# A quantised feed-forward layer by pairs of batches, in place of batch by batch

## The chip, the cores and the metric

The program runs on one core of a Trainium2 chip (trn2). The core has a matrix engine (TensorE, PE), a vector engine (VectorE, DVE), a scalar engine (ScalarE, ACT), a general engine (GpSimd, POOL) and SyncE (SP), which issues the transfers. Each works through its own instruction list in order and waits for the others by semaphores. The metric is the device time of one execution in microseconds; lower is better.

## What is computed

The reference is a decoder block of two layers over 32 batches of 256 tokens with 256 features. Each layer is a gated cross-attention on 77 context rows and a gated feed-forward layer. Layer 0's feed-forward layer is a mixture of experts, layer 1's is quantised. The change touches the latter alone:

```python
def act_quant(x):
    scale = 127.0 / jnp.clip(jnp.max(jnp.abs(x), axis=-1, keepdims=True), 1e-05)
    return jnp.clip(jnp.round(x * scale), -128, 127) / scale
...
h = bit_linear(x, w1)                     # quantised x, weights in -1, 0, 1; 256 -> 1024
h = depthwise_conv1d(h.transpose(0, 2, 1), conv_w, conv_b)   # 3 taps along the tokens
h = h.transpose(0, 2, 1)
h = jax.nn.silu(h)
return bit_linear(h, w2)                  # 1024 -> 256
...
x = x + jnp.tanh(g_ffn[1]) * _L1_ffn_ref(_layernorm(x, axis=-1), L1_ffn_w1, L1_ffn_conv_w, L1_ffn_conv_b, L1_ffn_w2)
```

## The kernel before

x stays in SBUF, 64 tiles of 128 tokens, two tiles a batch. The program has four stages one after the other: attention of layer 0, mixture of experts, attention of layer 1, and the quantised layer, whose code is between lines 1575 and 1930. Each engine's instructions there are written out by hand, in the order in which that engine runs them, as a `body(i, par)` for batch i that also holds work of batches i + 1 to i + 3; `slots` runs it for 32 batches, two turns to a loop iteration.

One batch goes this way:

1. VectorE, `stat`: mean and variance of both tiles (L1616, L1619, L1621).
2. GpSimd, `norm`: reciprocal deviation by a power (L1800), centring (L1803), product with the deviation (L1807), into `dxn`, of which there are two.
3. VectorE, `front`: largest magnitude of each token (L1628), its scale (L1630, L1632), and the way back (L1635).
4. ScalarE, `quant1`: product with the scale plus 1536 into float16, which rounds (L1754). GpSimd, `scaled`: takes 1536 away (L1815) and multiplies by the way back (L1818).
5. TensorE, `front`: four transposes into bank 0 (L1865). ScalarE, `high`: the part that the matrix engine's fast format holds (L1761); VectorE, `low`: the rest (L1639).
6. TensorE, `hidden`: for two of the eight channel blocks of 128 at a time, four matmuls each of 256 columns (L1877), into one of the banks 1 to 3, which the table `h_bank` assigns in turn.
7. The filter. ScalarE, `taps`: left tap of 255 elements into `left` (L1740), middle tap with bias into `cv` (L1741). VectorE, `taps`: right tap on top (L1647). GpSimd, `taps`: sum with `left`, two channel blocks at once (L1824). ScalarE, `silu`: four blocks at once (L1747).
8. TensorE, `turn_g`: 16 transposes into banks 4 to 7 (L1890). VectorE, `largest`: four maxima (L1653); `scales`: four instructions of two elements a partition (L1658 to L1663).
9. ScalarE, `quant2`: four times 512 elements into float16 (L1729). TensorE, `turn_q2`: 16 transposes (L1898) back into the banks 4 and 6; VectorE, `copy_q2` (L1669).
10. TensorE, `second`: two times nine matmuls into banks 5 and 7 (L1906, L1907). VectorE, `residual` (L1675). SyncE stores the batch.

The ring through the four banks 4 to 7 is closed by this wait of `turn_g`:

```python
            def turn_g(i, par):
                if early(i, 1):
                    pe.wait_ge(S("w2sum"), 1)
                else:
                    wait(pe, "y2", i)
```

so the next batch's values are transposed when the last residual has been added.

## Time and profile before

| | |
|---|---|
| median of 3 runs | 1951.06 us (1947.58 to 1951.95) |
| the profiled execution | 1953.57 us, its span 1951.7 us |
| busy, whole span | PE 1650.2 us (85%), DVE 1352.0 (69%), ACT 1064.7 (55%), POOL 903.7 (46%) |
| last stage | 1449 to 1951.7 us |

The profile counts an engine as busy while an instruction runs on it; issue, register work and waits are not. Instructions of one engine can overlap by a part of their latency, so that sixteen of 0.6 us mean can take less than their sum; the distance from start to start shows the real rate. A mean granted clock of 1.0 is 2.4 GHz.

### The profile page before, as it was taken

How to read it: one execution, taken by the hardware profiler on the slowest of the kernel's cores; microseconds unless marked ns; L12 is line 12 of the kernel's file. 1: busy time of each engine (PE TensorE's matmuls, PEld its weight loads, DVE VectorE, ACT ScalarE, POOL GpSimd, SP SyncE). 2: the span in 40 equal slices, each digit the busy share in tenths (PEclk: the TensorE clock that was granted, in tenths of full speed). 3: DMA queues.
4: the chain of work that ended last, by engine and by line, in shares of the span. 5: the costliest groups of instructions: out<-in, count | busy, mean ns of one | idle time of the engine just before them, and what ended most of it. 6: DMA issues, size and time to landing. Idle time of an engine off the chain costs nothing.

```text
span 1951.7 us, 46979 instructions
## 1 busy us (share of the span) xinstructions
PE 1650.2 (85%) x15607; PEld 1374.4 (70%) x15608; DVE 1352.0 (69%) x3435; ACT 1064.7 (55%) x1888; POOL 903.7 (46%) x1136
## 2 busy tenths in 40 slices
PE   5999999998298879999949999999967777777776
PEld 4777777776298877888837777777746677667666
DVE  4677777775875554555557877887736888888886
ACT  2565656565132223333324555555528888888876
POOL 2443344332077776000065555555316666666663
PEclk8999999999599989999969999999967888888888
DMA  5122212220034424555421111111000000000000
GB/s 164 57 79 59 76 56 76 59 84 2 0 128 129 150 85 147 158 156 157 148 77 42 47 46 42 49 49 49 12 1 10 18 16 16 21 16 16 21 16 22
DMA packets 123136, 124.85 MB, mean 64 GB/s; under 512 B 12096, under 2 KB 112448, under 8 KB 123072
## 3 DMA queue, kind: packets, MB, share of 16 engines
q1 hardware_dynamic: 110784, 90.42, 15.5%
q0 software_dynamic: 12288, 33.57, 5.3%
q8 instruction: 41, 0.67, 0.1%
q14 instruction: 23, 0.19, 0.0%
HBM read 61.03 MB, written 62.91 MB: 64 GB/s over the span
## 4 chain that ended last, share of the span: by engine, by line
PE 53%; POOL 18%; issue 14%; ACT 7%; DVE 6%; DMA 1%; POOLq 1%; SPq 0%; ACTq 0%; DVEq 0%
PE psum L515 7%; PE psum L1472 7%; PE psum L524 6%; POOL slot_x L1208 6%; PE psum L560 6%; ACT prob L715 5%; PE psum L464 5%; POOL cv L1824 5%; PE psum L537 3%; PE psum L451 3%; PE psum L1487 3%; PE psum L482 3%; PE psum L1453 2%; POOL xq L1818 2%; POOL xq L1815 2%
## 5 line engine op out<-in xcount | busy, mean ns | idle before, releaser
L715 ACT ACTIVATE prob<-psum 77x2048 f32<-77x2048 f32 x128 | 239.9, 1874 | 131.6 <-PE psum L515 131.6
L864 DVE TENSOR_REDUCE mx<-psum 128x8 f32<-128x616 f32 x256 | 204.4, 798 | 98.2 <-PE psum L482 95.4
L1824 POOL TENSOR_TENSOR cv<-cv,left 128x512 f32<-128x512 f32 x128 | 163.0, 1274 | 152.7 <-DVE cv L1647 152.7
L981 POOL TENSOR_TENSOR rstd<-var,half_neg 128x2 f32<-128x2 f32 x64 | 45.5, 711 | 267.0 <-DVE var L810 266.9
L1741 ACT ACTIVATE cv<-psum,cb,cw 128x256 f32<-128x256 f32 x256 | 154.7, 604 | 0.0
L998 POOL TENSOR_TENSOR kBh<-kTh,cst 128x308 fp32r<-128x308 f32 x128 | 87.0, 699 | 144.5 <-ACT kTh L682 61.9
L1472 PE MATMUL psum<-w_gu,xeT 128*128 x576 | 152.2, 387 | 0.0
L1208 POOL DMA_INDIRECT slot_x<-xb,sidx x128 | 130.2, 1017 | 45.2 <-issue 44.8
L1028 POOL DMA_INDIRECT yg<-slot_y,idx x128 | 126.3, 986 | 34.4 <-issue 34.2
L1877 PE MATMUL psum<-xqh,w1q 128*128 128x256 f32 x512 | 132.2, 346 | 5.0 <-DVE xql L1639 5.0
L1647 DVE SCALAR_TENSOR_TENSOR cv<-psum,cw,cv 128x255 f32<-128x255 f32 x256 | 111.5, 477 | 33.8 <-ACT cv L1741 33.2
L1740 ACT ACTIVATE left<-psum,cw 128x255 f32<-128x255 f32 x256 | 129.4, 505 | 6.2 <-PE psum L1877 5.8
L1547 DVE TENSOR_TENSOR he<-ge,psum 128x128 f32<-128x128 f32 x144 | 41.5, 288 | 130.4 <-ACT ge L1538 130.4
L1865 PE MATMUL psum<-cst,xq 128*128 128x128 f32 x128 | 30.9, 385 | 117.9 <-POOL xq L1818 117.9
L524 PE MATMUL psum<-prob,vt 77*32 77x256 f32 x2048 | 125.8, 387 | 5.1 <-ACT prob L715 3.8
L1472 PEld LDWEIGHTS psum<-w_gu,xeT 128*128 128x128 f32 x576 | 106.9, 191 | 24.1 <-issue 10.9
L1729 ACT ACTIVATE q<-psum,bsc 128x512 f16<-128x512 f32 x128 | 81.1, 692 | 77.9 <-DVE bsc L1662 77.9
L1877 PE MATMUL psum<-xql,w1q 128*128 128x256 f32 x512 | 121.7, 326 | 0.0
L482 PE MATMUL psum<-kBh,qh 64*128 64x308 f32 x512 | 105.7, 409 | 17.2 <-DVE mx L864 11.7
L1538 ACT ACTIVATE ge<-psum 128x128 f32<-128x128 f32 x144 | 39.9, 277 | 143.1 <-PE psum L1472 143.1
L722 ACT ACTIVATE oR<-psum 128x512 f32<-128x512 f32 x128 | 76.4, 597 | 66.8 <-PE psum L524 66.8
L1865 PEld LDWEIGHTS psum<-cst,xq 128*128 128x128 f32 x128 | 19.3, 188 | 125.7 <-POOL xq L1818 71.4
(236 smaller groups left out, 4981.6 us busy)
## 6 DMA issues: line engine op xcount, KB each, us to landing
slot_x<-zeros SPq DMA_DIRECT2D x32, 576.0 KB, 4.5
xe<-slot_x SPq DMA_DIRECT2D x144, 128.0 KB, 2.0
slot_y<-ye SPq DMA_DIRECT2D x144, 128.0 KB, 1.7
x<-in_x SPq DMA_DIRECT2D x32, 256.0 KB, 3.0
out<-x SPq DMA_DIRECT2D x32, 256.0 KB, 2.1
ctx<-in_ctxT SPq DMA_DIRECT2D x32, 154.0 KB, 3.6
slot_x<-xb,sidx POOLq DMA_INDIRECT x128, 2.4
...
```

Source lines behind the costliest of these rows:

```text
L482: mm = pe.matmul(pair[:, 512 * g:512 * g + 4 * CTX], qh[par][rows, hf, t * P:(t + 1) * P], kBh[par][rows, hf].rearrange("p s k -> p (s k)" ...
L515: mm = pe.matmul(banks[j][0:CTX, r * SEQ:(r + 1) * SEQ], w_, m_, start=n == 0, stop=n == 3)
L524: mm = pe.matmul(banks[r // 2][32 * c:32 * (c + 1), r % 2 * SEQ:(r % 2 + 1) * SEQ], vt[0:CTX, par, 4 * r + c, :], prob[0:CTX, 4 * r + c, : ...
L715: act.activation(prob[0:CTX, HH * hf:HH * (hf + 1), :].rearrange("p h n -> p (h n)"), row_banks[0:CTX, :], ACT.Exp, scale=DK ** -0.5).then ...
L864: dve.tensor_reduce(mx[:, t, :].rearrange("p (g s r) -> p g s r", g=2, s=2)[:, :, :, 2 * hf:2 * hf + 2], pair.rearrange("p (g c) -> p g c" ...
L1028: pool.indirect_dma_start(yg[par][:, n, :], None, slot_y[:], bass.IndirectOffsetOnAxis(ap=idx[par][:, n:n + 1], axis=0)).then_inc(S(f"yg{p ...
L1208: pool.indirect_dma_start(slot_x[:], bass.IndirectOffsetOnAxis(ap=sidx[r][:, n:n + 1], axis=0), xb[r][:, t, :], None).then_inc(S(f"sent{r} ...
L1472: mm = pe.matmul(bk(r % 2, 1)[:, 0:2 * INTER], xeT[r % 2][:, k, :], weights_of(w_gu[:, k], register), start=k == 0, stop=k == 1)
L1740: act.activation(left[:, c, 1:SEQ], hb[:, 0:SEQ - 1], ACT.Copy, scale=cw[:, c, 0:1])
L1741: act.activation(cv[par][:, c, :], hb, ACT.Identity, scale=cw[:, c, 1:2], bias=cb[:, c:c + 1]).then_inc(S("mid"), 1)
L1824: pool.tensor_tensor(c, c, left[:, 2 * b:2 * b + 2, :], ALU.add).then_inc(S("conv"), 1)
L1877: mm = pe.matmul(banks[h_bank[par][b]][:, c % 2 * SEQ:(c % 2 + 1) * SEQ], w1q[:, k, c * P:(c + 1) * P], part_[par][:, k, :], start=n == 0 ...
```

## The change

Everything in the last stage goes by pairs of batches: 16 turns in place of 32.

- The filter and its input are wide. `hidden(i, c)` computes one channel block of both batches by four matmuls of 512 columns, into bank 1 or 2 in turn. Left and right tap are 2 x 255 elements in one instruction, the middle tap 512, the sum with `left` 512 (one block of two batches in place of two blocks of one), `silu` two blocks of two batches (1024).
- Centring and quantising are merged. GpSimd centres only (`centre`); the maximum is taken of the centred rows, in one instruction for the pair, and multiplied by the reciprocal deviation afterwards (two new instructions of four elements a partition); the quantisation's scale holds the deviation.
- Banks. Bank 3, once of the filter, takes the second half of a batch: transposes of the quantised values, twice, each followed by its copy, and then the output of both tiles. Banks 4 to 7 hold the transposed filter output alone and come free after the second quantisation. The high and low parts of the input have one buffer for a pair, once two for a batch; `q2` and `q2T` have two.
- The order of all engines is written anew. `pair_turns` runs `body` with a lead of 3 or 4 turns.

On VectorE a turn i now runs: right tap 5 of pair i + 1, statistics of pair i + 4, copy of batch 0's first tile, low part of batch 0 of pair i + 2, tap 6, copy of its second tile, tap 7, low part of batch 1, maxima and scales of batch 1, token maxima of pair i + 4, taps 0 and 1 of pair i + 2, residual of batch 0, token scales, tap 2, copy, tap 3, first half of the maxima of batch 0 of pair i + 1, copy, second half, scales, tap 4, residual of batch 1.

The diff, cut to its core:

```diff
-        dxn = [fb(f"dxn{i}", [P, TPB, D]) for i in (0, 1)]
-        am = fb("am", [P, TPB])
-        asc, ainv = ([fb(f"{n}{i}", [P, TPB]) for i in (0, 1)] for n in ("asc", "ainv"))
-        q1 = fb("q1", [P, TPB, D], F16)
-        xq = fb("xq", [P, TPB, D])
-        xqh, xql = ([fb(f"{n}{i}", [P, 2, SEQ], F32R) for i in (0, 1)] for n in ("xqh", "xql"))
-        left = fb("left", [P, HC, SEQ])
-        cv = [fb(f"cv{i}", [P, HC, SEQ]) for i in (0, 1)]
+        dxc = fb("dxc", [P, TPP, D])
+        am, asc = (fb(n, [P, TPP]) for n in ("am", "asc"))
+        ainv = [fb(f"ainv{i}", [P, TPP]) for i in (0, 1)]
+        q1 = fb("q1", [P, TPP, D], F16)
+        xq = fb("xq", [P, TPP, D])
+        xqh, xql = (fb(n, [P, 2, PAIR, SEQ], F32R) for n in ("xqh", "xql"))
+        left = fb("left", [P, HC, PAIR, SEQ])
+        cv = [fb(f"cv{i}", [P, HC, PAIR, SEQ]) for i in (0, 1)]
-        q2 = fb("q2", [P, TPB, HID], F16)
-        q2T = fb("q2T", [P, TPB, HC, P], F16)
-        h_bank = ((1, 2, 3, 1), (2, 3, 1, 2))
+        q2 = [fb(f"q2_{b}", [P, TPB, HID], F16) for b in range(PAIR)]
+        q2T = [fb(f"q2T_{b}", [P, TPB, HC, P], F16) for b in range(PAIR)]
...
+        def h_bank(c):
+            return banks[1 + c % 2].rearrange("p (b n) -> p b n", b=PAIR)
+        def g_bank(t, h):
+            return banks[4 + 2 * t + h]
...
+        def pair_turns(eng, body, lead):
+            for i in range(-lead, 0):
+                body(i, i % 2)
+            slots(eng, TURNS, body, tail=3)
+        def have(i):
+            return not isinstance(i, int) or 0 <= i < TURNS
...
+            def token_max(i):
+                wait(dve, "centred", 2 * i + 2)
+                dve.tensor_reduce(am[:], dxc[:], AX.X, ALU.max, apply_absolute_value=True).then_inc(S("am"), 1)
+            def token_scales(i, par):
+                wait(dve, ("rstd", FFN), i + 1)
+                wait(dve, "am", 4 * i + 1)
+                dve.tensor_tensor(am[:], am[:], drstd[:], ALU.mult).then_inc(S("am"), 1)
+                wait(dve, "am", 4 * i + 2)
+                dve.tensor_scalar(am[:], am[:], 1e-5, 1.0 / 127.0, ALU.max, ALU.mult).then_inc(S("am"), 1)
+                wait(dve, "am", 4 * i + 3)
+                if not early(i, 2):
+                    wait(dve, "xq", 2 * (i - 1))
+                dve.tensor_scalar(ainv[par][:], am[:], wback[:, 0:1], None, ALU.mult)
+                dve.reciprocal(asc[:], am[:]).then_inc(S("am"), 1)
+                wait(dve, "am", 4 * i + 4)
+                dve.tensor_tensor(asc[:], asc[:], drstd[:], ALU.mult).then_inc(S("asc"), 1)
...
+            def tap(i, par, c):
+                wait(dve, "mid", 8 * i + c + 1)
+                dve.scalar_tensor_tensor(cv[par][:, c, :, 0:SEQ - 1], h_bank(c)[:, :, 1:SEQ], cw[:, c, 2:3],
+                                         cv[par][:, c, :, 0:SEQ - 1], ALU.mult, ALU.add).then_inc(S("tap"), 1)
...
+                if have(i + 1):
+                    tap(i + 1, 1 - par, 5)
+                if have(i + 4):
+                    stat(i + 4)
+                if have(i):
+                    copy_q2(i, 0, 0)
+                if have(i + 2):
+                    low(i + 2, 0)
+                if have(i + 1):
+                    tap(i + 1, 1 - par, 6)
+                if have(i):
+                    copy_q2(i, 0, 1)
...
+            pair_turns(dve, body, 4)
...
+            def taps(i, par, c):
+                wait(act, "h_mm", 8 * i + c + 1)
+                if not early(i, 1):
+                    wait(act, "conv", 8 * (i - 1) + c + 1)
+                if c == 0 and not early(i, 2):
                     wait(act, "gT_mm", 4 * (i - 1))
+                act.activation(left[:, c, :, 1:SEQ], h_bank(c)[:, :, 0:SEQ - 1], ACT.Copy, scale=cw[:, c, 0:1])
+                act.activation(cv[par][:, c, :, :], h_bank(c), ACT.Identity, scale=cw[:, c, 1:2],
+                               bias=cb[:, c:c + 1]).then_inc(S("mid"), 1)
...
+            def rsqrt(i):
                 wait(pool, ("var", FFN), i + 1)
                 if not early(i, 1):
+                    wait(pool, "asc", i)
+                pool.tensor_tensor(drstd[:], dvar[:], repeat(half_neg[:, 0:1], [[0, TPP]]), ALU.pow).then_inc(S(("rstd", FFN)), 1)
+            def centre(i, b):
+                wait(pool, ("mv", FFN), 4 * i + 4)
+                if not early(i, 1):
+                    wait(pool, "q1", 2 * (i - 1) + b + 1)
+                pool.tensor_tensor(dxc[:, of_pair(b), :], x[:, two_tiles(i, b), :],
+                                   repeat(dmv[:, TPB * b, 0:1], [[2, TPB], [0, D]]), ALU.subtract).then_inc(S("centred"), 1)
+            def scaled(i, par, b):
+                wait(pool, "q1", 2 * i + b + 1)
+                if not early(i, 1):
+                    wait(pool, "xqT_mm", 2 * (i - 1) + b + 1)
+                o = xq[:, of_pair(b), :]
+                pool.tensor_tensor(o, q1[:, of_pair(b), :], repeat(offset[:], [[0, TPB], [0, D]]),
+                                   ALU.subtract).then_inc(S("whole"), 1)
+                wait(pool, "whole", 2 * i + b + 1)
+                pool.tensor_tensor(o, o, repeat(ainv[par][:, of_pair(b)], [[1, TPB], [0, D]]), ALU.mult).then_inc(S("xq"), 1)
...
+            def conv(i, par, c):
+                wait(pool, "tap", 8 * i + c + 1)
+                o = cv[par][:, c, :, :].rearrange("p b n -> p (b n)")
+                pool.tensor_tensor(o, o, left[:, c, :, :].rearrange("p b n -> p (b n)"), ALU.add).then_inc(S("conv"), 1)
...
+            def hidden(i, c):
+                if c == 0:
+                    wait(pe, "xql", 2 * i + 2)
+                wait(pe, "tap", 8 * i + c - 1)
+                for n, part_ in enumerate((xqh, xql)):
+                    for k in range(2):
+                        mm = pe.matmul(banks[1 + c % 2][:], w1q[:, k, c * P:(c + 1) * P],
+                                       part_[:, k, :, :].rearrange("p b n -> p (b n)"),
+                                       start=n == 0 and k == 0, stop=n == 1 and k == 1)
                 mm.then_inc(S("h_mm"), 1)
...
+                if have(i + 2):
+                    turn_x(i + 2, 1)
+                if have(i):
+                    turn_g(i, par, 1, 0)
+                    turn_g(i, par, 1, 1)
+                if have(i + 2):
+                    hidden(i + 2, 0)
+                    hidden(i + 2, 1)
+                if have(i):
+                    second(i, 0)
...
+            pair_turns(pe, body, 3)
```

How the order moves, at two places. First VectorE, in the loop, from the low part of the input to the residual; before:

```order
L1621 TENSOR_SCALAR dvar<-dmv 128x2
L1639 TENSOR_TENSOR xql0<-psum,xqh0 128x512
L1669 COPY q2T<-psum 128x1024 x2
L180 REGISTER_ALU
L1647 SCALAR_TENSOR_TENSOR cv1<-psum,cw,cv1 128x255 x2
L1675 ISA
L1675 SCALAR_TENSOR_TENSOR x<-psum,binv,x 128x256
```

and in the changed kernel (`xql` is the low part, `q2T` the copy of the second quantisation's transposes, `cv` the filter's sums):

```order
L1693 COPY q2T_0<-psum 128x1024
L180 ISA
L1667 TENSOR_TENSOR xql<-psum,xqh 128x2x256
L180 REGISTER_ALU
L1672 SCALAR_TENSOR_TENSOR cv1<-psum,cw,cv1 128x2x255
L180 REGISTER_ALU
L1693 COPY q2T_0<-psum 128x1024
```

The two copies of a batch stood side by side and now have a low part and a right tap between them; the tap is one instruction where two stood.

Second TensorE, in the loop, from the transposes of the quantised input (`xq`) to those of the second quantisation (`q2`); before:

```order
L1865 MATMUL psum<-cst,xq 128x128 x4
L180 REGISTER_ALU
L1877 MATMUL psum<-xqh1,w1q 128x256 x2
L1877 MATMUL psum<-xql1,w1q 128x256 x2
L1877 MATMUL psum<-xqh1,w1q 128x256 x2
L1877 MATMUL psum<-xql1,w1q 128x256 x2
L1898 MATMUL psum<-ident16,q2 128x128 x16
```

and in the changed kernel, from the transposes of `q2` on (`cst,cv` are the transposes of the filter's output):

```order
L1941 MATMUL psum<-ident16,q2_1 128x128 x8
L180 ISA
L1929 MATMUL psum<-cst,cv1 128x128 x8
L180 REGISTER_ALU
L1919 MATMUL psum<-xqh,w1q 128x512 x2
L1919 MATMUL psum<-xql,w1q 128x512 x2
L1941 MATMUL psum<-ident16,q2_1 128x128 x8
L180 REGISTER_ALU
L1929 MATMUL psum<-cst,cv1 128x128 x8
```

The sixteen transposes of `q2` are split in two, with those of the next pair's filter output and one channel block of the pair after it between them.

## Rows read from the trace of the kernel before

**Rows 1.** Windows: span; busy us and count of PE, PEld, DVE, ACT, POOL; clock; DMA

```profile
1500.00:1890.00 390.00, 292.53 (x2257) 272.01 (x2258) 333.30 (x821) 322.05 (x656) 260.88 (x239) 0.84 0.05 18
1449.00:1952.00 503.00, 365.73 (x2760) 336.72 (x2760) 403.09 (x998) 394.43 (x801) 316.25 (x288) 0.82 0.05 17
```

**Rows 2.** Waits of the last stage: waiter <- awaited; us, times, longest

```profile
PE psum L1865 <- POOL xq L1818: 117.9, 32, 6.6
ACT q L1729 <- DVE bsc L1662: 77.9, 32, 4.1
```

**Rows 3.** Timeline of VectorE: start, us, instruction; first and last batch's maxima

```profile
1482.14 2.47 DVE L1653 TENSOR_REDUCE bm<-psum 128x1 f32<-128x512 f32 x4
...
1938.97 2.48 DVE L1653 TENSOR_REDUCE bm<-psum 128x1 f32<-128x512 f32 x4 [0.75 <-PE psum L1890]
```

**Rows 4.** Timeline of VectorE in the steady part

```profile
1663.77 1.04 DVE L1658 SCALAR_TENSOR_TENSOR bm<-bm 128x2 f32<-128x2 f32 x1
...
1665.26 0.87 DVE L1647 SCALAR_TENSOR_TENSOR cv<-psum,cw,cv 128x255 f32<-128x255 f32 x2
1666.04 0.74 DVE L1616 BATCH_NORM_STATS2 dst_<-x 128x6 f32 x2
...
1678.38 0.16 DVE L1658 SCALAR_TENSOR_TENSOR bm<-bm 128x2 f32<-128x2 f32 x1
```

**Rows 5.** Groups by line, VectorE: busy us, mean ns | idle before

```profile
L864 DVE TENSOR_REDUCE mx<-psum 128x8 f32<-128x616 f32 x256 | 204.4, 798 | 98.2 <-PE psum L482 95.4
L1647 DVE SCALAR_TENSOR_TENSOR cv<-psum,cw,cv 128x255 f32<-128x255 f32 x256 | 111.5, 477 | 33.8 <-ACT cv L1741 33.2
L1653 DVE TENSOR_REDUCE bm<-psum 128x1 f32<-128x512 f32 x128 | 79.2, 682 | 0.7 <-PE psum L1890 0.7
L1658 DVE SCALAR_TENSOR_TENSOR bm<-bm 128x2 f32<-128x2 f32 x32 | 27.3, 852 | 1.1
L1621 DVE TENSOR_SCALAR dvar<-dmv 128x2 f32<-128x2 f32 x32 | 12.2, 381 | 1.1
```

**Rows 6.** ScalarE: groups by line, then its timeline (left, middle, left tap)

```profile
L1741 ACT ACTIVATE cv<-psum,cb,cw 128x256 f32<-128x256 f32 x256 | 154.7, 604 | 0.0
L1729 ACT ACTIVATE q<-psum,bsc 128x512 f16<-128x512 f32 x128 | 81.1, 692 | 77.9 <-DVE bsc L1662 77.9
L1754 ACT ACTIVATE q<-dxn,asc 128x256 f16<-128x256 f32 x64 | 29.2, 507 | 16.1 <-DVE asc L1632 15.9
...
1653.49 0.50 ACT L1740 ACTIVATE left<-psum,cw 128x255 f32<-128x255 f32 x1
1653.85 0.60 ACT L1741 ACTIVATE cv<-psum,cb,cw 128x256 f32<-128x256 f32 x1
1654.30 0.51 ACT L1740 ACTIVATE left<-psum,cw 128x255 f32<-128x255 f32 x1
```

**Rows 7.** GpSimd: groups by line, then one row of its timeline

```profile
L1824 POOL TENSOR_TENSOR cv<-cv,left 128x512 f32<-128x512 f32 x128 | 163.0, 1274 | 152.7 <-DVE cv L1647 152.7
L1807 POOL TENSOR_TENSOR dxn<-dxn,drstd 128x512 f32<-128x512 f32 x32 | 33.3, 1040 | 2.9
...
1663.76 1.04 POOL L1818 TENSOR_TENSOR xq<-xq,ainv 128x512 f32<-128x512 f32 x1
```

**Rows 8.** Timeline of TensorE: slow and fast matmuls, transposes, the pause

```profile
1651.20 0.63 PE L1877 MATMUL psum<-xql,w1q 128*128 128x256 f32 x2
1651.63 0.63 PE L1877 MATMUL psum<-xqh,w1q 128*128 128x256 f32 x2
...
1657.79 0.40 PE L1877 MATMUL psum<-xqh,w1q 128*128 128x256 f32 x2
1658.03 0.40 PE L1877 MATMUL psum<-xql,w1q 128*128 128x256 f32 x2
...
1659.28 1.96 PE L1890 MATMUL psum<-cst,cv 128*128 128x128 f32 x16
1664.93 1.11 PE L1865 MATMUL psum<-cst,xq 128*128 128x128 f32 x4 [3.69 <-POOL xq L1818]
```

466 lines of the change are left out of this document (217 added, 249 removed).

## The prediction

> **What bounds the kernel now.** I read the windows first, then the waits, then each engine's rows. The change touches only the last stage (layer 1's quantised feed-forward layer), which fills 1449 to 1952 us [rows 1]. In its steady part VectorE is busy 333.3 of 390 us (85%), ScalarE 322.1 (83%), TensorE 292.5 (75%), GpSimd 260.9 (67%). No engine is full: 15% of VectorE's time is lost, and it is the fullest. The waits say where the ring is: ScalarE waits 77.9 us for the scale of the second quantisation, TensorE 117.9 us for the quantised input [rows 2]. Batch 0's first maximum starts at 1482.14 and batch 31's at 1938.97 [rows 3]: 456.83 / 31 = 14.74 us for a batch, 29.47 for two. Ahead of it lie 33 us of filling, behind it 13 us.
>
> So the stage is 33 + 31 x 14.74 + 13 us, and the question is what takes the place of 29.47 us per pair, how much longer filling gets, and how much longer draining.
>
> **VectorE, per pair.** Now: 85.5% of 29.47 = 25.2 us busy, 4.3 not.
> - Third filter tap: sixteen instructions of 255 elements become eight of 510. Two of them take 1666.04 - 1665.26 = 0.78 us start to start, 0.39 each [rows 4], though one lasts 477 ns [rows 5]. Price of width: maxima of 616 and 512 elements take 798 and 682 ns [rows 5], 1.1 ns an element, so 255 more are 0.27 us: 0.66 each. Bounds: no cost of width gives 0.39, none shared gives 0.78; the slope comes from neighbours in kind, so I take it. 16 x 0.39 - 8 x 0.66 = 1.0 us saved.
> - Statistics: four bn_stats and four bn_aggr stay, one variance, one wait and its memset go: about 0.5 us, of which the variance alone is 0.38 [rows 5].
> - First quantisation: two reductions of 512 become one of 1024 (0.1 us saved by the same slope), and six small instructions become five, two of them new products with the reciprocal deviation: 0.4 us saved, one instruction of the variance's size [rows 5].
> - Maxima, scales, copies, low parts, residuals stay, in number and size.
>
> That is 25.2 - 2.0 = 23.2 us. Against it stands a stall. The first instruction of the scales (two elements) takes 0.16 us at 1678.38 but 1.04 us at 1663.77, and there it ends with GpSimd's product of 1663.76 [rows 4, 7]; its mean is 852 ns [rows 5]. It reads two SBUF tensors, and so do both new products. Each can wait from nothing to a whole filter sum of 1.27 us [rows 7]; with GpSimd at 67% now and 68% after, the first is nearest to this row (0.69 us more than bare), the second follows it closely and I take 0.3: +1.0. Sum 24.2 us busy, bounds 23.2 and 25.7.
>
> The Trainium skill (SBUF — State Buffer, "SBUF: two separate sides") calls this pair of ports an exclusive lock held for the whole instruction, taken by a VectorE instruction with two SBUF inputs too. The rows of the scales agree (1.04 against 0.16 us); it speaks against this change, which adds two such instructions. That is rival C below.
>
> **ScalarE, per pair.** 322.1 / 390 x 29.47 = 24.3 us busy. A left tap and a middle tap take 1653.85 - 1653.49 = 0.36 and 1654.30 - 1653.85 = 0.45 us start to start [rows 6], sixteen pairs 12.9 us. Quantising 512 and 256 elements takes 692 and 507 ns [rows 6]: 0.18 us for 256 more. Eight wide pairs: 8 x (0.54 + 0.63) = 9.4. Left: 20.8 us.
>
> **GpSimd, per pair.** 260.9 / 390 x 29.47 = 19.7 us. Two products of centred rows by the deviation (1040 ns each) and one power go, the filter sums stay eight of 512 elements [rows 7]. Left: about 17 us.
>
> **TensorE, per pair.** 22.1 us busy at a mean granted clock of 0.84 [rows 1]. At 2.4 GHz two filter-input matmuls of 256 columns start 0.24 us apart (1657.79 to 1658.03), at 1.2 GHz 0.43 us [rows 8]. Sixty-four of 256 (7.7 us) become 32 of 512 (at most 7.7): saving 0 to 0.5. It was at 1.2 GHz after its pause of 3.7 us for the quantised input [rows 8]; in the new order that transpose no longer stands behind all other work, and by the walk below no pause exceeds 2 us. Left: 19 to 22 us.
>
> VectorE is the bound, by 3.4 us over ScalarE. Does the order let it run? I laid the above prices along the new order of a turn, VectorE without a pause. The filter works on two banks now: TensorE (1.0 us), ScalarE (1.2), VectorE (0.7), about 3 us a cycle, eight filters on two banks 12 us at least, inside 24. Maxima banks: transposes 0.95 each, maxima 1.25, scales to 1.5, quantising 2.3: 7.5 us a batch, 15 a pair. Output bank: transposes 0.7 and copy 0.7, twice, second matrix 2.0, residual 0.9: 7 us a batch. All fit, since the order puts work of another pair in every gap. The tight places have 0.5 to 0.9 us to spare: the low part of the second batch (tap 5 frees filter 7, which frees the single high buffer, then transposes, copy), and the third filter tap 2, which trails taps 0 and 1 by one trip through TensorE and ScalarE. If TensorE is at 1.2 GHz there, each loses about 0.6 us. I add 0.7 us for these and keep 0.6 us of gaps between small instructions: 24.2 + 0.6 + 0.7 = **25.5 us a turn**; bounds 24.0 (no stall, no wait) and 27.5 (full stalls, each tight place late).
>
> **Filling and draining.** Now the first maximum comes 33 us after the start. For a pair: statistics +0.6, second centring +1.1, wider reduction +0.5, the second batch's scaling behind the first's +2, its transposes, high and low +2; the eight filters cost two banks in turn 1.7 us each instead of the 0.8 of a narrow pair, +7. TensorE's order also puts four filters of pair 1 ahead of pair 0's first transposes. +14: first maximum at 1496. Then 15 turns to the last pair's first maximum: 12 full ones (306 us); two without statistics and first quantisation (VectorE 20, ScalarE about 20, so 21.5 each, 43 us); one without new filters (16.5 us: maxima banks 15). Behind the last first maximum came 13 us; now there are the second maximum with a copy (3), scales, quantising four blocks (3), transposes and maxima of the second batch (3.5), scales, quantising, transposes, copies, second matrix, residual, store (11.5): 21 us.
>
> 1496 + 306 + 43 + 16.5 + 21 = 1882.5 us of span. The profiled execution was 1953.57 us, 1.9 above its span and 2.5 above the median of the runs (1951.06): 1882.5 + 1.9 - 2.5 = **1882 us**, 3.5% less.
>
> **Rivals.**
> A. As forecast, the turn between 24.0 and 27.5 us. Each us of a turn is worth 13 us in all: 12 to 14 turns. So 1862 to 1908. Chance 0.71.
>
> B. VectorE stays the bound, but the ordered walk slips: four or more of its thirty waits are late by 0.5 to 1 us each turn because the ring of two filter banks leaves nothing to overlap. For it: now 4.3 us of 29.47 are such losses, in an order that was also written out by hand. Against: those came from one wait for the scale (ScalarE idle 77.9 us [rows 2]), which the new order fills with another pair's filters. Turn 28.5 us: 1882 + 13 x 3 = 1921. Chance 0.14.
>
> C. The stall grows: every small VectorE instruction that the lock can hold (eleven a turn) waits a full filter sum, since GpSimd's sums now come back to back. 11 x 1.27 = 14.0 us in place of 2 x 0.69 for the scales and the 1.0 added: the turn is 25.5 + 11.6 = 37.1 us, the total 1882 + 13 x 11.6 = 2033. That is the skill's rule at its worst (the page named above). For it: the rows of the scales. Against: four small ones behind the first run bare today, the lock catches one in a group. Chance 0.02.
>
> D. TensorE falls to 1.2 GHz and stays. For it: it was there after each pause, mean clock 0.84. Its turn would be 32 x 0.43 = 13.7, 36 second-matrix instructions at 0.21 = 7.7, 72 transposes at 1.96 / 16 = 0.12 = 8.8 [rows 8]: 30.2 us plus handovers, 31.5. Total 1882 + 13 x 6 = 1960, slower than before. It decides from a turn of 30.8 us: (1951 - 1882) / 13 = 5.3 above mine. Against: in this stage it came back to 2.4 GHz in every batch, and the longest pauses go. The Trainium skill (TensorE: Matmul & The Clock Gate, "HAM oscillation — how this bites in real kernels") says repeated pauses between bursts keep throttling it; the fall after 3.7 us here agrees, and by that rule shorter pauses could cost too. Chance 0.05.
>
> E. Shorter than 1862: width costs less than its slope and no product stalls (turn 23.5): 1856. Chance 0.08.
>
> **The numbers.** A, with E's upper edge and the lower part of B, gives 1862 to 1915: it leaves out E (0.08), half of B (0.07) and C and D (0.07), a little over 0.2, so I put the ends at 1858 and 1918. What a measurement of this kernel can tell from no change is about 0.2%, 4 us. Faster: A, B and E, 0.93, less 0.02 for mishaps in between that meet the old time. Faster 0.91, same 0.02, slower 0.07.
>
> **What would show it.** In the new profile: third taps of 510 elements at about 0.74 us mean; left and middle taps about 0.69 and 0.79; no product of centred rows; distance of the same maxima from turn to turn 25.5 us; VectorE busy 90% or more and named as bound, ScalarE about 82%; granted clock above 0.84; first maximum near 1496. Wrong if VectorE's share is below 85% (then the order waits: rival B), if the small products average over 0.9 us (C), or if the clock lies under 0.7 (D).

## The result and the profile after

| | before | after |
|---|---|---|
| median of the runs | 1949.32 us (1946.23 to 1951.95, 4 runs) | 1877.07 us (1873.92 to 1883.86, 4 runs) |
| the profiled execution | 1953.57 us, span 1951.7 | 1875.47 us, span 1873.7 |
| busy, whole span | PE 1650.2 us (85%), DVE 1352.0 (69%), ACT 1064.7 (55%), POOL 903.7 (46%) | PE 1600.4 us (85%), DVE 1325.4 (71%), ACT 1014.2 (54%), POOL 861.7 (46%) |

The ratio is 0.963, with an interval of 0.961 to 0.966. 1882 us was forecast.

The windows of the kernel after, columns as in [rows 1]; the first is the steady part and answers to the first of [rows 1], the last is the filling:

```profile
1500.00:1790.00 290.00, 227.46 (x1647) 178.26 (x1644) 280.10 (x592) 254.89 (x408) 204.66 (x179) 0.99 0.06 21
1449.00:1500.00 51.00, 25.68 (x82) 17.49 (x83) 33.17 (x73) 29.54 (x47) 35.11 (x33) 0.63 0.00 1
```

VectorE went from 85% to 97% busy, ScalarE from 83% to 88%, TensorE from 75% to 78%, GpSimd from 67% to 71%. The granted clock went from 0.84 to 0.99: from 1500 to 1790 us TensorE is at 2.4 GHz but for two stretches of some 3.5 us, which are shown below; its mean is 0.63 while the stage fills and 0.83 from 1845 to 1865 us. Now the waits of VectorE itself from 1500 to 1790 us (waiter <- awaited: us in all, times, longest), and the largest waits of the others from 1500 to 1800 us:

```profile
DVE x L1700 <- PE psum L1950: 2.0, 2, 1.0
DVE bm L1678 <- PE psum L1929: 1.2, 2, 0.6
DVE xql L1667 <- ACT xqh L1798: 0.7, 1, 0.7
```

```profile
POOL cv L1866 <- DVE cv L1672: 58.7, 37, 2.8
PE psum L1919 <- DVE cv L1672: 42.7, 25, 2.3
ACT left L1777 <- PE psum L1919: 32.1, 43, 2.5
```

VectorE waits 3.9 us in 290, and the others wait for its right tap. The 77.9 and 117.9 us of [rows 2] are gone from the top. The timeline of VectorE gives the length of a turn: maxima of the second batch, one turn apart, and the last rows of the stage.

```profile
1609.04 2.47 DVE L1678 TENSOR_REDUCE bm<-psum 128x1 f32<-128x512 f32 x4
...
1633.12 2.47 DVE L1678 TENSOR_REDUCE bm<-psum 128x1 f32<-128x512 f32 x4
...
1803.95 2.47 DVE L1678 TENSOR_REDUCE bm<-psum 128x1 f32<-128x512 f32 x4
...
1851.34 1.29 DVE L1678 TENSOR_REDUCE bm<-psum 128x1 f32<-128x512 f32 x2 [1.63 <-PE psum L1929]
```

The same maxima of the first pair start at 1510.93, those of pair 12 at 1803.95: 293.0 us for 12 turns, **24.4 us a turn**, where a pair took 29.47. That is a mean of two kinds of turn. Ten of the twelve have a granted clock of 1.00 and take 24.1 us in the mean; the other two, from 1583.18 and from 1730.07, take 25.8 us. The windows of one slow and one undisturbed turn:

```profile
1583.18:1609.04 25.86, 20.58 (x140) 16.25 (x140) 23.79 (x52) 21.36 (x36) 17.34 (x16) 0.93 0.06 21
1633.12:1657.35 24.23, 19.06 (x140) 14.92 (x140) 23.80 (x51) 21.35 (x36) 17.17 (x16) 1.00 0.06 22
```

VectorE has the same work in both. What differs shows in the timelines of TensorE and then of VectorE, in the slow turn:

```profile
1591.09 1.04 PE L1929 MATMUL psum<-cst,cv 128*128 128x128 f32 x8
1594.40 0.73 PE L1919 MATMUL psum<-xqh,w1q 128*128 128x512 f32 x2 [2.27 <-DVE cv L1672]
...
1596.01 1.91 PE L1929 MATMUL psum<-cst,cv 128*128 128x128 f32 x8
...
1597.96 1.29 DVE L1678 TENSOR_REDUCE bm<-psum 128x1 f32<-128x512 f32 x2 [0.57 <-PE psum L1929]
```

TensorE pauses 2.27 us, the clock falls to 1.2 GHz from about 1595.9 to 1599.4 us, eight transposes take 1.91 us where they took 1.04, and VectorE, which does not wait here in the other turns, waits 0.57 us for them and, at 1601.61, 0.99 us for the second matrix. The same happens behind the pause that ends at 1741.20. These two turns hold 3.1 of VectorE's 3.9 us of waits. A pause of 2.24 to 2.28 us stands at the same place in the undisturbed turns too; why the clock fell behind two of them, the runs do not show.

The first maximum of all starts at 1499.22 and the last pair's first at 1851.34; from there to the end it is 22.4 us.

Of the 5.05 us won per pair, VectorE's busy time gave 1.6 (25.2 us before; 97% of 24.42, so 23.6, after), its idle time 3.4 (4.3 before, 0.8 after). The groups of VectorE over the last stage, columns as in [rows 5]:

```profile
L1672 DVE SCALAR_TENSOR_TENSOR cv<-psum,cw,cv 128x510 f32<-128x510 f32 x128 | 93.7, 742 | 15.2 <-ACT cv L1778 14.1
L1654 DVE TENSOR_TENSOR am<-am,drstd 128x4 f32<-128x4 f32 x16 | 16.6, 1039 | 0.2
L1660 DVE TENSOR_SCALAR ainv<-am,wback 128x4 f32<-128x4 f32 x16 | 15.8, 986 | 1.0
L1656 DVE TENSOR_SCALAR am<-am 128x4 f32<-128x4 f32 x16 | 15.3, 958 | 0.5
L1684 DVE SCALAR_TENSOR_TENSOR bm<-bm 128x2 f32<-128x2 f32 x32 | 13.2, 413 | 1.1
L1663 DVE TENSOR_TENSOR asc<-asc,drstd 128x4 f32<-128x4 f32 x16 | 4.3, 267 | 0.5
```

The tap lasts 742 ns. Three instructions of four elements a partition last about 1 us each, which is no work: they wait for GpSimd. That is seen where the timelines of the two engines are laid side by side, VectorE first, GpSimd below:

```profile
1614.89 0.87 DVE L1700 SCALAR_TENSOR_TENSOR x<-psum,binv,x 128x256 f32 x2
1615.67 1.27 DVE L1654 TENSOR_TENSOR am<-am,drstd 128x4 f32<-128x4 f32 x1
1616.98 0.97 DVE L1656 TENSOR_SCALAR am<-am 128x4 f32<-128x4 f32 x1
1618.09 0.98 DVE L1660 TENSOR_SCALAR ainv<-am,wback 128x4 f32<-128x4 f32 x1
1618.98 0.17 DVE L1661 RECIPROCAL asc<-am 128x4 f32<-128x4 f32 x1
1619.18 0.16 DVE L1663 TENSOR_TENSOR asc<-asc,drstd 128x4 f32<-128x4 f32 x1
1619.28 0.75 DVE L1672 SCALAR_TENSOR_TENSOR cv<-psum,cw,cv 128x510 f32<-128x510 f32 x1
```

```profile
1614.40 2.53 POOL L1866 TENSOR_TENSOR cv<-cv,left 128x512 f32<-128x512 f32 x2 [2.40 <-DVE cv L1672]
1616.88 1.04 POOL L1858 TENSOR_TENSOR xq<-q,offset 128x512 f32<-128x512 f16 x1
1618.00 1.04 POOL L1861 TENSOR_TENSOR xq<-xq,ainv 128x512 f32<-128x512 f32 x1
```

GpSimd's instructions end at 1616.93, 1617.92 and 1619.04; the three small ones end at 1616.94, 1617.95 and 1619.07. While the stage fills and GpSimd is idle, at 1452.04, the same three take 0.16, 0.17 and 0.23 us.

### The profile page after: what moved, and what is told of

The parts are those of the page before. It is cut to its first block, busy times and chain, and to the rows that moved or that the text cites. A ratio compares the mean times of both kernels' runs of the same rounds, so it can differ in the third digit from the quotient of the medians.

```text
span 1873.7 us, 45237 instructions
## 1 busy us (share of the span) xinstructions
PE 1600.4 (85%) x15095; PEld 1281.7 (68%) x15096; DVE 1325.4 (71%) x3243; ACT 1014.2 (54%) x1632; POOL 861.7 (46%) x1088
## 4 chain that ended last, share of the span: by engine, by line
PE 59%; ACT 13%; DVE 12%; POOL 8%; issue 7%; DMA 1%; SPq 0%; ACTq 0%; DVEq 0%; POOLq 0%
PE psum L515 7%; PE psum L1472 7%; PE psum L524 7%; POOL slot_x L1208 6%; PE psum L560 6%; ACT prob L715 5%; PE psum L464 5%; PE psum L451 3%; PE psum L1487 3%; PE psum L537 3%; PE psum L1919 3%; PE psum L482 3%; ACT q L1767 2%; PE psum L1453 2%; DVE mx L864 2%
## 5 line engine op out<-in xcount | busy, mean ns | idle before, releaser
L1919 PE MATMUL psum<-xqh,w1q 128*128 128x512 f32 x256 | 94.0, 450 | 57.2 <-DVE cv L1672 50.0
L1472 PEld LDWEIGHTS psum<-w_gu,xeT 128*128 128x128 f32 x576 | 107.6, 192 | 24.3 <-issue 11.0
L1777 ACT ACTIVATE left<-psum,cw 128x510 f32<-128x510 f32 x128 | 89.1, 696 | 46.0 <-PE psum L1919 40.9
L482 PEld LDWEIGHTS psum<-kBh,qh 64*128 64x128 f32 x512 | 48.5, 186 | 83.0 <-issue 57.1
L1672 DVE SCALAR_TENSOR_TENSOR cv<-psum,cw,cv 128x510 f32<-128x510 f32 x128 | 93.7, 742 | 15.2 <-ACT cv L1778 14.1
L1778 ACT ACTIVATE cv<-psum,cb,cw 128x512 f32<-128x512 f32 x128 | 100.9, 789 | 0.0
L524 PEld LDWEIGHTS psum<-prob,vt 77*32 77x32 f32 x2048 | 61.0, 112 | 52.9 <-ACT prob L715 15.2
L1919 PEld LDWEIGHTS psum<-xqh,w1q 128*128 128x128 f32 x256 | 42.9, 199 | 77.7 <-DVE cv L1672 63.9
```

Source lines behind the costliest of these rows:

```text
L482: mm = pe.matmul(pair[:, 512 * g:512 * g + 4 * CTX], qh[par][rows, hf, t * P:(t + 1) * P], kBh[par][rows, hf].rearrange("p s k -> p (s k)" ...
L524: mm = pe.matmul(banks[r // 2][32 * c:32 * (c + 1), r % 2 * SEQ:(r % 2 + 1) * SEQ], vt[0:CTX, par, 4 * r + c, :], prob[0:CTX, 4 * r + c, : ...
L1472: mm = pe.matmul(bk(r % 2, 1)[:, 0:2 * INTER], xeT[r % 2][:, k, :], weights_of(w_gu[:, k], register), start=k == 0, stop=k == 1)
L1778: act.activation(cv[par][:, c, :, :], h_bank(c), ACT.Identity, scale=cw[:, c, 1:2], bias=cb[:, c:c + 1]).then_inc(S("mid"), 1)
L1919: mm = pe.matmul(banks[1 + c % 2][:], w1q[:, k, c * P:(c + 1) * P], part_[:, k, :, :].rearrange("p b n -> p (b n)"), start=n == 0 and k == ...
```

## The experiments

Each is the changed kernel with one edit. Two theories ran through them. One: the turn is VectorE's list, so what lengthens that list costs 12 to 14 turns of it, and what shortens another engine's work gives nothing. The other: an order written so tightly waits everywhere, and the turn is set by trips between engines. "Against the change" is the difference of the medians, 1877.07 us being the change's.

| run | median us | against the change | turn us | turns with a lower clock | the other turns, us |
|---|---|---|---|---|---|
| the change | 1877.07 | | 24.4 | 2 | 24.1 |
| e1_scales_early | 1869.83 | -7 | 23.9 | 8 | 23.3 |
| e2_narrow_right | 1891.11 | +14 | 25.3 | 5 | 24.8 |
| e3_merge_undone | 1886.18 | +9 | 24.7 | 7 | 24.5 |
| e4_narrow_mm | 1878.47 | +1 | 24.4 | 2 | 24.2 |
| e5_narrow_act | 1900.48 | +23 | 25.7 | 11 | 25.0 |
| e6_closed_ring | 2023.64 | +147 | 33.9 | 12 | |
| e7_scales_next_turn | 1874.46 | -3 | 24.0 | 12 | |
| e8_both_narrow | 1913.40 | +36 | 26.7 | 12 | |
| e9_copy_first | 1865.43 | -12 | 23.7 | 0 | 23.7 |
| e10_short_silu | 1879.71 | +3 | 24.7 | 5 | 24.1 |

The turn is the mean distance of the second batch's maxima over the 12 turns from pair 0 on; the expectations take 24.2 us for the changed kernel's, which is 24.4. The last two columns go by the mean granted clock of each turn: below 1.00, or 1.00. They come from one profiled execution of each kernel, so the number of such turns is a fact of that execution and not a mean. The kernel before had medians of 1947.69 to 1949.40 us beside these runs, and single runs of the change lie between 1873.92 and 1883.86 us: e4, e7 and e10 can't be told from the change.

### The stalled small instructions, moved

```diff
                 if have(i + 4):
                     token_max(i + 4)
+                    token_scales(i + 4, par)
...
-                if have(i + 4):
-                    token_scales(i + 4, par)
                 if have(i + 2):
                     tap(i + 2, par, 2)
```

> One step is moved: the five small instructions of the token scales stand directly behind the token maxima, where GpSimd waits for the first right tap, not behind the residual, where GpSimd has filter sums to do. Theory (VectorE is the bound, and in the changed kernel the scales lose about 3 us a turn to GpSimd, since the product of 128x4 takes 1039 ns, and the next two 958 and 986 ns, against 0.16 to 0.23 bare): the three fall below 0.3 us in the mean, the turn falls from 24.2 by 2 to 2.7 us until ScalarE (21.5 us of work a turn) binds, and the total by 25 to 35 us, to about 1847. Rival (the turn is set by the ring of waits between the engines, and VectorE merely fills it): the three get short, but the turn stays at 24.2 and the total within 4 us, since other waits take over.

Measured: 1869.83 us (1867.89 to 1871.02), ratio 0.960 (0.958 to 0.962). The stall went (262, 220 and 282 ns in the mean) and the time hardly did: 7 us, where the theory said 25 to 35 and the rival at most 4. Its timeline of VectorE, GpSimd being idle from 1635.9 to 1639.4:

```profile
1637.69 0.16 DVE L1654 TENSOR_TENSOR am<-am,drstd 128x4 f32<-128x4 f32 x1
1637.89 0.17 DVE L1656 TENSOR_SCALAR am<-am 128x4 f32<-128x4 f32 x1
1638.09 0.23 DVE L1660 TENSOR_SCALAR ainv<-am,wback 128x4 f32<-128x4 f32 x1
...
1641.98 0.75 DVE L1672 SCALAR_TENSOR_TENSOR cv<-psum,cw,cv 128x510 f32<-128x510 f32 x1 [1.25 <-ACT cv L1777]
```

and its windows and waits:

```profile
1500.00:1790.00 290.00, 239.68 (x1668) 188.20 (x1667) 258.19 (x600) 257.44 (x410) 206.30 (x182) 0.94 0.06 21
```

```profile
DVE cv L1672 <- ACT cv L1777: 19.7, 15, 2.2
```

VectorE is busy 89% where it was 97%, and its tap 2 now waits 1.25 us and more. Tap 2 needs the bank that tap 0 freed, filled again by TensorE and worked on by ScalarE; the stalled scales stood exactly in that trip and covered it. This wait stands at a granted clock of 1.00 (1638 to 1642 us), so it is not a matter of the clock. Over the twelve turns VectorE's busy time fell by 2.1 us a turn (23.5 to 21.4), and the turn by 0.5. The clock has a share in that: in the four turns at 2.4 GHz the turn is 23.3 us, 0.8 less than the change's 24.1, but in the other eight the clock fell behind the same pause of TensorE, and those take 24.3. So most of the stall stood in the shadow of the trip, and part of what was won went with the clock.

The next two runs give the scales a place that does not uncover the trip.

```diff
                 if have(i + 1):
                     tap(i + 1, 1 - par, 5)
+                if have(i + 3):
+                    token_scales(i + 3, 1 - par)
...
                 if have(i + 2):
                     tap(i + 2, par, 0)
                     tap(i + 2, par, 1)
+                if have(i + 4):
+                    token_max(i + 4)
```

with ScalarE's first quantisation set behind the second, where its scale is ready.

> Three steps moved: the token scales stand at the head of the next turn, behind right tap 5, where GpSimd waits for the variance; the token maxima stand behind right taps 0 and 1, so that nothing holds those up and something fills the wait for tap 2; ScalarE's first quantisation stands behind the second one of batch 0. In e1 the three stalled instructions got short (1039 to 262 ns and the like) but 1.2 to 2.2 us of waiting for ScalarE's middle tap 2 came in their place. Theory (both, the stall and the trip of tap 2, have to be out of VectorE's way): the turn falls to 21.5 to 22.5 us and the total to 1845 to 1857. Rival (ScalarE's own load binds at 23.5 us a turn already): 1865 to 1872, as e1.

Measured: 1874.46 us (1869.78 to 1875.38), ratio 0.960 (0.958 to 0.963), an interval that overlaps the change's own. Nearer to the rival. The stall is gone here too (239, 290 and 283 ns), and this took its place, in the timeline of TensorE:

```profile
1629.11 0.61 PE L1941 MATMUL psum<-ident,q 128*128 128x128 f16 x8 [2.55 <-DVE q2T L1693]
...
1630.71 3.17 PE L1929 MATMUL psum<-cst,cv 128*128 128x128 f32 x16
```

The scales and the statistics now stand ahead of the copy that TensorE waits for. It pauses 2.55 us, and the sixteen transposes behind take 3.17 us, where sixteen took 1.96 us [rows 8]. All twelve turns of this run have such a fall. The granted clock is the last number but two in these windows, of the transposes and of the 3 us after them:

```profile
1629.00:1634.00 5.00, 4.77 (x30) 4.61 (x31) 4.63 (x8) 4.44 (x7) 5.00 (x6) 0.66 0.00 0
1634.00:1637.00 3.00, 3.00 (x22) 2.39 (x21) 2.52 (x7) 2.08 (x4) 1.27 (x2) 1.00 0.00 0
```

The filter's taps follow late: VectorE waits 21.3 us in 290 for ScalarE's middle tap. So the next run puts the copy first. On ScalarE the first quantisation goes behind a tap and a high part, on GpSimd filter sum 5 ahead of the power, and VectorE and TensorE change as this cut diff against e7 shows:

```diff
                 if have(i + 1):
                     tap(i + 1, 1 - par, 5)
+                if have(i):
+                    copy_q2(i, 0, 0)
                 if have(i + 3):
                     token_scales(i + 3, 1 - par)
+                if have(i + 1):
+                    tap(i + 1, 1 - par, 6)
+                if have(i + 2):
+                    low(i + 2, 0)
                 if have(i + 4):
                     stat(i + 4)
-                if have(i):
-                    copy_q2(i, 0, 0)
...
             def body(i, par):
+                if have(i):
+                    turn_g(i, par, 1, 0)
                 if have(i + 2):
                     turn_x(i + 2, 1)
```

> On top of e7, what its trace shows late is moved in all four orders. VectorE: first copy ahead of the token scales, tap 6, low part of batch 0, statistics, low part of batch 1, second copy, tap 7. ScalarE: tap 6 and the high part ahead of both first quantisations. GpSimd: filter sum 5 ahead of the power. TensorE: half of the transposes of batch 1 ahead of those of the input. In e7 TensorE sat 2.6 us a turn behind the copy that stood after the statistics, and then ScalarE 1.5 us behind TensorE. Theory (a coupled ring of VectorE and ScalarE work with TensorE's place in between; each alone has 21 us a turn): the turn falls from 24 to 22 to 23 us and the total to 1848 to 1862. Rival (23.5 to 24 us is a floor that any order meets, since VectorE and ScalarE hand the two filter banks to each other): 1868 or more.

Measured: 1865.43 us (1860.91 to 1868.27, 5 runs), ratio 0.956 (0.953 to 0.959): the fastest version of all, 12 us under the change, still above the range of the theory and just under the rival's 1868.

```profile
1500.00:1790.00 290.00, 234.24 (x1713) 180.26 (x1714) 270.21 (x611) 264.73 (x419) 209.43 (x183) 1.00 0.07 22
```

Its timeline of VectorE:

```profile
1630.77 1.02 DVE L1684 SCALAR_TENSOR_TENSOR bm<-bm 128x2 f32<-128x2 f32 x1
...
1641.51 0.81 DVE L1689 TENSOR_SCALAR binv<-bm,wback 128x2 f32<-128x2 f32 x1
```

The clock is 1.00 in all twelve turns, but VectorE (93%) and ScalarE (91%) are now nearly level, part of the stall has gone to the scales of the second quantisation (`bm` 508 ns on average, once 413, and `binv` 451, once 227), and ScalarE waits for just these. I read from this that what is left is spread over both engines; no further order was tried. At 2.4 GHz e1's turn is shorter than this one (23.3 against 23.7 us); in these executions e9 is ahead of e1 (23.9 in the mean) only by the falls of the clock that it does not have. Its TensorE pauses 1.45 us at most from 1510 to 1800 us.

### Widths taken back, one by one

The right tap as two instructions of 255 elements; the left and middle taps likewise; the matmuls as 64 of 256 columns; and all three taps narrow at once:

```diff
-                dve.scalar_tensor_tensor(cv[par][:, c, :, 0:SEQ - 1], h_bank(c)[:, :, 1:SEQ], cw[:, c, 2:3],
-                                         cv[par][:, c, :, 0:SEQ - 1], ALU.mult, ALU.add).then_inc(S("tap"), 1)
+                for b in range(PAIR):
+                    ins = dve.scalar_tensor_tensor(cv[par][:, c, b, 0:SEQ - 1], h_bank(c)[:, b, 1:SEQ], cw[:, c, 2:3],
+                                                   cv[par][:, c, b, 0:SEQ - 1], ALU.mult, ALU.add)
+                ins.then_inc(S("tap"), 1)
```

> Right tap alone undone: two instructions of 255 elements in place of one of 510. Theory (VectorE bound): 8 x (0.78 - 0.66) = 1.0 us more a turn, 14 turns, so 13 to 16 us slower than the changed kernel, about 1892. Rival (ring of waits): within 4 us of 1877.

Measured: 1891.11 us (1886.2 to 1894.69), ratio 0.972 (0.970 to 0.974), +14. The turn grew by 0.9 us (24.4 to 25.3), where 16 x 0.39 - 8 x 0.66 = 1.0 was the prediction's price. In the turns at 2.4 GHz VectorE's busy time grew by 0.9 us (23.5 to 24.4) and the turn by 0.6; the rest goes with the clock, which fell in five turns and not in two. Work added to VectorE lengthens the turn by the larger part of it.

```diff
-                act.activation(left[:, c, :, 1:SEQ], h_bank(c)[:, :, 0:SEQ - 1], ACT.Copy, scale=cw[:, c, 0:1])
-                act.activation(cv[par][:, c, :, :], h_bank(c), ACT.Identity, scale=cw[:, c, 1:2],
-                               bias=cb[:, c:c + 1]).then_inc(S("mid"), 1)
+                for b in range(PAIR):
+                    act.activation(left[:, c, b, 1:SEQ], h_bank(c)[:, b, 0:SEQ - 1], ACT.Copy, scale=cw[:, c, 0:1])
+                    ins = act.activation(cv[par][:, c, b, :], h_bank(c)[:, b, :], ACT.Identity, scale=cw[:, c, 1:2],
+                                         bias=cb[:, c:c + 1])
+                ins.then_inc(S("mid"), 1)
```

> Left and middle tap alone undone on ScalarE: four instructions of half the width in place of two. ScalarE gets 8 x (4 x 0.40 - 1.23) = 3 us more a turn, from 21.2 to 24.3 us, as much as VectorE's whole turn. Theory (VectorE alone bounds): the spare 3 us take it, the total rises by 0 to 8 us. Rival (after e1: ScalarE's rows stand in the same ring as VectorE's third tap, since the first single move gave 7 us where 25 were expected): every filter block's trip gets 0.37 us longer and ScalarE binds too: 1.5 us or more a turn, 18 us or more in all.

Measured: 1900.48 us (1897.11 to 1903.66), ratio 0.974 (0.971 to 0.977), +23, in the range of the rival (18 or more).

```profile
1500.00:1790.00 290.00, 227.28 (x1550) 178.37 (x1550) 260.76 (x558) 274.16 (x564) 195.18 (x171) 0.95 0.06 20
```

ScalarE is busy 95% and VectorE 90%: the bound changed sides. ScalarE's room under VectorE was less than the work given back to it, so the wide ScalarE instructions are worth more than the wide right tap, though ScalarE is not the bound of the changed kernel. The clock fell in eleven of the twelve turns; the one without took 25.0 us, 0.9 over the change's, so about a third of the 1.3 us goes with the clock, as far as one turn can say.

> All three taps undone to 255 and 256 elements, the order by pairs, the banks and the merging stay. This is what the new order alone gives against the kernel before. Theory (additive): the sum of e2's 14 us and of what e5 shows. If e5 is near 0, 1891; if the rival of e5 holds, above 1905. Against the kernel before (1948) 40 us or more remain in either case, since the order and the banks gave the larger part.

Measured: 1913.40 us (1909.73 to 1921.14), ratio 0.982 (0.978 to 0.986), +36, about the sum of 14 and 23, and 36 us under the kernel before, where 40 or more was expected. So with narrow taps the new order, banks and merging together still win 36 us of the 72, and the widths of the taps the other 36.

```diff
+                for b in range(PAIR):
+                    for n, part_ in enumerate((xqh, xql)):
+                        for k in range(2):
+                            mm = pe.matmul(banks[1 + c % 2][:, b * SEQ:(b + 1) * SEQ], w1q[:, k, c * P:(c + 1) * P],
+                                           part_[:, k, b, :], start=n == 0 and k == 0, stop=n == 1 and k == 1)
```

> Filter-input matmuls alone undone: 64 of 256 columns a turn in place of 32 of 512. Theory (VectorE bound): TensorE has 24.2 - 19 = 5 us to spare a turn, each block gets at most 0.1 us longer, the total stays within 5 us of 1877. Rival (the change paid through TensorE, whose granted clock rose from 0.84 to 0.99): the total rises by more than 15 us.

Measured: 1878.47 us (1874.71 to 1880.52), ratio 0.964 (0.962 to 0.967), +1. The width of the matmuls is worth nothing that can be measured. The clock fell in two turns, as in the change, so this run says nothing on the rival's point, what the higher clock is worth.

### The merging undone

GpSimd multiplies the centred rows by the deviation again, and VectorE's two products go.

```diff
-                dve.tensor_tensor(am[:], am[:], drstd[:], ALU.mult).then_inc(S("am"), 1)
...
-                dve.tensor_tensor(asc[:], asc[:], drstd[:], ALU.mult).then_inc(S("asc"), 1)
...
+                pool.tensor_tensor(dxc[:, of_pair(b), :], dxc[:, of_pair(b), :],
+                                   repeat(drstd[:, of_pair(b)], [[1, TPB], [0, D]]), ALU.mult).then_inc(S("centred"), 1)
```

> Merging alone undone: GpSimd multiplies the centred rows by the reciprocal deviation (two more instructions of 1.04 us a turn, 17.3 + 2.1 = 19.4 us of work), and VectorE has neither of the two products. Theory (VectorE bound, and what it loses is the wait for GpSimd): VectorE loses the first product's 1.04 us and the second's 0.27, gains nothing else, but the next small instruction takes part of the stall: 0.5 to 1.2 us less a turn, the total 7 to 17 us below the changed kernel; GpSimd has room. Rival (merging is what paid, since it relieves GpSimd and shortens the way of the input): 10 us or more slower.

Measured: 1886.18 us (1881.59 to 1887.27), ratio 0.968 (0.966 to 0.970), +9 where -7 to -17 was expected and the rival said 10 or more. I was wrong, and the groups of VectorE show one part of why:

```profile
L1653 DVE TENSOR_SCALAR am<-am 128x4 f32<-128x4 f32 x16 | 16.7, 1046 | 0.1
L1657 DVE TENSOR_SCALAR ainv<-am,wback 128x4 f32<-128x4 f32 x16 | 14.8, 926 | 1.0
L1681 DVE TENSOR_SCALAR bm<-bm 128x2 f32<-128x2 f32 x32 | 16.8, 524 | 1.1
L1684 DVE TENSOR_SCALAR binv<-bm,wback 128x2 f32<-128x2 f32 x32 | 17.1, 535 | 0.0
```

With the product gone, the instruction behind it waits in its place (1046 ns), and the scales of the second quantisation, at 169 and 227 ns in the changed kernel, are caught as well, since GpSimd is busy 225.08 us of 290 and not 204.66. VectorE is busy 97% without the two instructions. That is worth 0.3 us a turn, 3.7 us in twelve. The other part stands before the turns: the second maxima of the first pair start at 1516.68 where they started at 1510.93 us, 5.7 us later of 10.4 in the span, since up to there VectorE waits 15.9 us for centred rows and not 7.3. So the rival's second reason, the shorter way of the input, gave the larger part. Merging pays, though it lengthens the list of the bound: it shortens the filling and gives GpSimd less to hold VectorE with.

### The banks' ring closed again

The second matrix and the residual set ahead of the next batch's transposes, and these wait for them, as in the kernel before. The cut diff of TensorE:

```diff
             def turn_g(i, par, b, h):
                 wait(pe, "silu", 4 * i + 2 * h + 2)
                 wait(pe, "q2", 4 * i + 2 * b)
+                wait(pe, "y2", 2 * i + b)
...
                 if have(i):
+                    second(i, 0)
                     turn_g(i, par, 1, 0)
                     turn_g(i, par, 1, 1)
```

> The new bank plan's freedom alone taken back: the filter output of a batch is transposed only when the batch before it has its residual added, as in the kernel before; the second matrix and the residual are moved ahead of it in both orders. Widths, merging and work stay. Theory (the larger part of the gain, 3.4 of 5.2 us a turn, is VectorE's idle time, which the opened ring closed): a ring of transposes, maxima, scales, quantising, transposes, copy, second matrix, residual, about 12 us a batch with other work between, comes back; VectorE idles 2 us or more a turn, the total rises by 20 to 60 us. Rival (the widths and the merging gave the gain, the banks nothing): within 5 us of 1877.

Measured: 2023.64 us (2021.45 to 2027.71), ratio 1.038 (1.035 to 1.041), +147: the right direction, several times the size expected, and slower than the kernel before. Its windows, and its waits:

```profile
1500.00:1790.00 290.00, 189.48 (x1202) 142.43 (x1200) 209.49 (x440) 186.02 (x299) 146.94 (x130) 0.90 0.05 16
```

```profile
ACT left L1775 <- PE psum L1917: 104.2, 26, 8.4
DVE x L1700 <- PE psum L1949: 29.1, 17, 3.6
DVE bm L1678 <- PE psum L1928: 20.6, 17, 1.2
```

No engine is above 72%. The wait is passed on: VectorE's residual waits for TensorE, the maxima behind it wait for the transposes that waited for the residual, and the taps behind all of them hold the two banks of the filter, so that ScalarE waits up to 8.4 us. I had priced the wait alone, not what is queued behind it. The run also moves steps and not the wait only, so the 147 us are the price of this order with this wait, not of the wait by itself. The clock fell in every turn too (0.90 in the window).

### Is ScalarE a bound too?

`silu` on 256 of its 1024 elements. This leaves three quarters of that function out.

```diff
-                o = cv[par][:, 2 * s_:2 * s_ + 2, :, :].rearrange("p c b n -> p (c b n)")
+                o = cv[par][:, 2 * s_:2 * s_ + 2, :, :].rearrange("p c b n -> p (c b n)")[:, 0:256]
```

> The changed kernel with silu left out on three quarters of the elements: 256 instead of 1024 in each of its instructions, so ScalarE has about 4 x 0.5 = 2 us less a turn, and VectorE, GpSimd and TensorE the same as in the changed kernel. Theory A (VectorE alone sets the turn of the changed kernel, since it is busy 96% there): no more than 5 us less. Theory B (ScalarE is a second bound in the same ring, as e5's 23 us for 3 us a turn suggest): 10 to 20 us less.

Measured: 1879.71 us (1877.27 to 1884.73), ratio 0.964 (0.961 to 0.968), no gain.

```profile
1500.00:1790.00 290.00, 229.18 (x1628) 179.43 (x1627) 276.12 (x588) 221.85 (x402) 200.76 (x176) 0.97 0.06 20
```

ScalarE fell from 88% to 76%, VectorE is at 95% (97% in the change). The turn of 24.7 us holds five turns with a lower clock; the others take 24.1 us, as in the change. Together with e2 (+14) this says that in the changed kernel VectorE's list is the turn, and ScalarE is only near.

## Why the prediction was right

Case A held: 1877 us against 1882, and VectorE the bound. By its own steps:

- **Filling** was put at 1496 and was 1499.22: +3.2 us.
- **The turn** was put at 25.5 us and was 24.42. Over the 12 full turns that is 293.0 us against 306: -13.0. The rest, up to the last pair's first maximum, took 59.1 us against 59.5.
- **Draining** was put at 21 us and was 22.4: +1.4. Together -8.8, which is 1882.5 - 1873.7 of span. The profiled execution was 1.6 us under the median of its kernel here, where the one before was above; so 5 us remain between forecast and median.

Inside the turn two terms were mis-sized. That the sum is near has a share of luck: two errors of nearly 2 us a turn cancelled, as the item on VectorE's busy time shows.

- **Waits and gaps, 1.3 us.** VectorE lost 0.8 us a turn to both, of which 3.1 / 12 = 0.3 us come from the two falls of the clock, at the residual and the maxima and not at the places that I had named. Of those, tap 2 behind one trip through TensorE and ScalarE did not wait, because the stalled scales filled the time; e1 shows that wait come out when they do not. Of the low part's tight place, 0.7 us in twelve turns is all that is seen.
- **VectorE busy, 24.2 us.** It was 23.6. The stall's net size was near the truth, its place was not: I gave the first new product 0.69 us, the second 0.3, and the old instructions nothing more. Read from the steady part (1500 to 1790 us), the first product took 1.28 us, the two that were there before, `am` and `ainv`, 0.97 and 1.05, and the second product 0.16; against 0.16, 0.17 and 0.23 when GpSimd is idle that is 2.7 us a turn. In exchange the scales of the second quantisation stalled less, 413 ns instead of 852 [rows 5], twice a turn, and the variance no longer at all, 169 ns instead of 381 [rows 5]. All stalls together, as the group means of the steady part less those with GpSimd idle: before, 882, 304, 403 and 372 ns for `bm`'s first and second, `dvar` and `am`, against 160, 170, 170 and 170, each twice a pair, 2.6 us; after, the 2.7 us and twice 0.31 for `bm`, 3.4. So +0.8 net where +1.0 was put. That is luck: the new stall was 1.7 us above the forecast, and 2.0 us of old stall went, of which my sum held at most 0.4. As the busy time fell by 1.6, the rest of the list shortened by 2.4 us and not by the 2.0 that I counted. Where the last 0.4 us lies I have not shown; with fewer waits more instructions may overlap the one before, as taps do (0.66 us from start to start, 0.74 long).
- **Width of the tap**: 742 ns as forecast (0.74), start to start 0.66 (1625.20 to 1625.86). e2 bears out the price of width, 1.0 us, by VectorE's busy time, +0.9 us a turn at 2.4 GHz. Left and middle taps of ScalarE took 696 and 789 ns; 0.69 and 0.79 were forecast. ScalarE's 20.8 us a turn came out as 88% of 24.42 = 21.5.
- **TensorE** left 1.2 GHz behind, as forecast, in ten of twelve turns: its longest pauses in the steady part are about 2.3 us (I had said none above 2), against the 3.69 of [rows 8]. How much of the gain over the kernel before, whose clock fell in every pair, is the clock's own, no run separates. Here, in the timeline of TensorE, is such a pause, and the four matmuls of 512 columns behind it, at 2.4 GHz: the groups of two start 0.57 us apart, where two of 256 columns started 0.24 us apart at 2.4 GHz and 0.43 at 1.2 [rows 8].

```profile
1620.08 0.73 PE L1919 MATMUL psum<-xqh,w1q 128*128 128x512 f32 x2 [2.26 <-DVE cv L1672]
1620.65 0.63 PE L1919 MATMUL psum<-xql,w1q 128*128 128x512 f32 x2
```

One of the prediction's own signs of being wrong came near: the first of the two small products took 1039 ns, the second 267, so 0.65 us together in the mean, where 0.9 would have spoken for C. Of the rivals, B (28.5 us a turn) looked for waits that VectorE did not have. C (every small instruction of VectorE stalled) was right for three of the eleven, and for them up to its full price of a GpSimd instruction each; the second quantisation's first scale stalled 0.3 us, and the reciprocals not at all. The Trainium skill (SBUF — State Buffer, "SBUF: two separate sides") says that GpSimd shares one pair of ports with VectorE instructions that have two SBUF inputs or run in a mode that needs both ports, and that whoever comes second waits for the whole instruction. The trace agrees: 1039 ns on average for the product of two SBUF tensors against 160 bare. D came in small: in two of the change's twelve turns, at 1.7 us each (25.8 against 24.1), and in all twelve of e7, e8 and e6. So the margin to D is not large. D's price for a transpose was also too low: I took a transpose at 0.12 us from a row that stands, by its window, at a clock of 1.00; e7's took 3.17 / 16 = 0.20 at a mean of 0.60, the change's 1.91 / 8 = 0.24 behind the pause at 1594.40. Two of the prediction's products and sums are slightly off and move nothing: 36 x 0.21 is 7.6 and not 7.7 us, and the output bank's rows add up to 5.7 us a batch and not 7.
